# A fused four-layer kernel on eight cores: the order of the calls on every engine ahead of its recurrence

## The chip, the cores and the metric

The kernel runs as one program on 8 cores of one Trainium2 chip. Each core takes two of the 16 batch rows and computes everything for them; the cores exchange nothing. The metric is device time in microseconds of the slowest core. Cores 0 to 3 are one die, cores 4 to 7 the other.

## The reference, cut to what matters

```python
# x: (16, 128, 256), cond: (16, 256), all float32
x = x + L0(x, cond)   # attention over channels: 16 heads of 8 channels, keys of 256 tokens-of-channels masked by cond
x = x + L1(x, cond)   # RMS norm * (1 + scale) + shift, 16 heads of 16, RMS norm of q and k, softmax, o + o @ W_out
x = x + L2(x, cond)   # layer norm, 16 heads of 128, softmax, out_w, gate; layer norm, 256 -> 1024 -> 256 GELU, gate
x = x + L3(cond, x)   # GRU: h0 = cond, 128 steps, each needs the state of the step before
# L0:  Q, K, V = proj(Wq), proj(Wk), proj(Wv)
#      att = softmax(mask(Q K^T / sqrt(8))); y = att V
# L3 step: r, z = sigmoid(i_r + h_r), sigmoid(i_z + h_z); n = tanh(i_n + r * h_n); h = (1 - z) * n + z * h
```

## The kernel before, in words

The kernel is written engine by engine. TensorE (PE), ScalarE (ACT), VectorE (DVE) and GpSimd (POOL) each run a list of calls written out by hand in `phase_attention` (TensorE's from line 599, ScalarE's from 895, VectorE's from 1198, GpSimd's from 1319). Every call waits on semaphores for its inputs and then issues its instructions; an engine never passes a call whose wait is open. So the order in the list decides who stands behind whom. SyncE issues the loads in one order (lines 345 to 358) and is not changed.

- The channel attention (L0) has 32 heads per core. Head n lies in row group n % 4 of TensorE (32 partitions each). `scores_by_query(n)` (L413, four matmul records of 256 columns a head) makes scores whose maximum `channel_maxes(n)` (L1039, VectorE) takes. After 8 maxima `turn_max(f)` (L431) turns them and `add_max(f)` (L1031) adds them to the queries. Then `scores_by_key(n)` (L445) makes the scores again, `channel_exps(n)` (L829, ScalarE) takes the exponential, and `channel_pv(g)` (L461) multiplies four heads by their values. Four banks turn for the scores by query: head n waits for the maximum of head n-4. Three banks turn for the scores by key: head n waits for the exponential of head n-3.
- `project` (L379 to L386) makes queries and keys; the first key product needs the row of the mask that `bias_row` (L1000, L1002) makes on VectorE. `first_k` (L1017) copies the first keys. `values` (L393) makes the values. GpSimd clears the space of the values, `vz` (L1337, 2048 columns), and writes its ones (L1341). Before all that, `warm_up` runs matmuls on a cleared tile (L421).
- `select_sums`, `select` (L473, L483), `channel_recip`, `channel_norm`, `channel_add` (L1047 to L1060) close L0 for each of the two rows. `condition` (L213) with `embedding` and `adaption` (L222 to L253) makes the vectors of scale and shift.
- The token attention (L1) follows for rows c = 0 and 1: `turn_x`, `proj_k`, `proj_q`, `proj_v`, `turn_k`, `turn_q`, `scores` (L555), `turn_p` (L564), `pv` (L581, L585), `out_proj` (L595). Its norms need a power on GpSimd (L1369, L1374, L1379). VectorE's `set_up` (L1074) scales two small columns and waits for all four small loads of `load_l1` (`small_loaded`, 16 * 4).
- The head attention (L2, calls with `h.`): `h.project` (L1506, L1510), `h.scores` (L1522), `h.turn_p` (L1534), `h.pv` (L1547), `h.out_proj` (L1562); then the feed-forward (`f.`): `f.turn_x` (L1768), `f.up` (L1780), `f.down` (L1789), `f.turn_x3` (L1822).
- The recurrence (L2074 and the lines around it) runs 128 steps with late work of the second half tucked in. The change does not touch it.

The wait that `set_up` opens with, and the wait of GpSimd ahead of its clear:

```python
            def set_up():
                dve.wait_ge(m.small_loaded, 16 * 4)
...
            pool.wait_ge(padded, 2)
            c.link(nc.gpsimd.memset(vz, 0.0))
```

Of the kernel before, what the change touches and what calls it, by code (L numbers as in the profile page):

```python
# [12 lines left out]
P = 128  # L13
# [13 lines left out]
PAIR = 2  # L27
# [4 lines left out]
WARM = 3  # L32
# [239 lines left out]
def phase_attention(nc, a, m, sem, out):  # L272
# [69 lines left out]
    with nc.Block() as block:  # L342
# [26 lines left out]
        def _(pe):  # L369
# [242 lines left out]
            for n in range(11, 15):  # L612
                scores_by_query(n)
            for n in range(3):
                scores_by_key(n)
            scores_by_query(15)
            scores_by_query(16)
            scores_by_key(3)
            scores_by_query(17)
            scores_by_key(4)  # L620
            scores_by_query(18)
            scores_by_key(5)
            turn_max(1)
            scores_by_key(6)
            for n in range(19, 22):
                scores_by_query(n)
            for n in range(7, 10):
                scores_by_key(n)
            scores_by_query(22)
            scores_by_query(23)  # L630
            channel_pv(0)
            channel_pv(1)
            for n in range(24, 27):
                scores_by_query(n)
            for n in range(10, 13):
                scores_by_key(n)
            turn_max(2)
            scores_by_query(27)
            channel_pv(2)
            for n in range(28, 32):  # L640
                scores_by_query(n)
            for n in range(13, 18):
                scores_by_key(n)
# [10 lines left out]
            scores_by_key(24)  # L654
            scores_by_key(25)
            channel_pv(4)
            turn_x(0)
            channel_pv(5)
            scores_by_key(26)
# [3 lines left out]
            for n in range(27, 30):  # L663
                scores_by_key(n)
            channel_pv(6)
            scores_by_key(30)
# [20 lines left out]
            proj_q(1)  # L687
            proj_v(1)
            out_proj(0)
            turn_k(1)  # L690
# [7 lines left out]
            turn_p(1, 0)  # L698
            h.scores(0, 0)
            for n in range(3):  # L700
                h.project(0, 1, n)
            scores(1, 2)
            h.project(0, 2, 0)
            scores(1, 3)
            turn_p(1, 1)
            h.scores(0, 1)
            pv(1, 0)
            pv(1, 1)
            turn_p(1, 2)
            h.project(0, 2, 1)  # L710
            h.project(0, 2, 2)
            turn_p(1, 3)
            h.scores(0, 2)
            pv(1, 2)
            pv(1, 3)
            h.turn_p(0, 0)
            h.project(0, 3, 0)
            h.turn_p(0, 1)
            h.pv(0, 0)
            out_proj(1)  # L720
            h.project(0, 3, 1)
            h.project(0, 3, 2)
            h.scores(0, 3)
            h.turn_p(0, 2)
            h.turn_x(1)
            h.pv(0, 1)
            for n in range(3):
                h.project(1, 0, n)
            h.turn_p(0, 3)
            h.scores(1, 0)  # L730
            h.project(1, 1, 0)
            h.pv(0, 2)
            h.project(1, 1, 1)
            h.project(1, 1, 2)
# [6 lines left out]
            h.turn_p(1, 1)  # L741
            h.pv(1, 0)
            h.project(1, 3, 0)
            h.project(1, 3, 1)
            h.out_proj(0, 0)
            h.pv(1, 1)
            h.scores(1, 3)
            h.turn_p(1, 2)
            h.project(1, 3, 2)
            h.pv(1, 2)  # L750
            for n in range(1, 7):
                h.out_proj(0, n)
            h.turn_p(1, 3)
            h.out_proj(0, 7)
            h.out_proj(0, 8)
            h.pv(1, 3)
            for n in range(9, 16):
                h.out_proj(0, n)
# [5 lines left out]
            f.turn_x(0)  # L764
            for n in range(4):
                f.up(n)
# [8 lines left out]
            f.turn_x3(0)  # L775
# [15 lines left out]
        def _(act):  # L791
# [111 lines left out]
            copy_q1(1, 0)  # L903
            copy_q1(1, 1)
            copy_k(1, 1)
# [3 lines left out]
            for n in range(18, 23):  # L909
                channel_exps(n)  # L910
            square(0)
            for n in range(23, 27):
                channel_exps(n)
            square_k(0)
            square_q(0)
            copy_v(0)
            for n in range(27, 32):
                channel_exps(n)
# [10 lines left out]
            square_k(1)  # L929
            square_q(1)  # L930
            copy_v(1)
            exps(1, 0)
            h.copy_v(0, 0)
            copy_pt(1, 0)
            h.exps(0, 0)
            h.copy_v(0, 1)
            exps(1, 1)
            exps(1, 2)
            copy_pt(1, 1)
            exps(1, 3)  # L940
            h.exps(0, 1)
            copy_pt(1, 2)
            copy_pt(1, 3)
            h.copy_pt(0, 0)
            h.copy_v(0, 2)
            h.copy_pt(0, 1)
            h.exps(0, 2)
# [5 lines left out]
            h.copy_pt(0, 3)  # L953
            h.copy_pt(1, 0)
            h.copy_v(1, 1)
            h.exps(1, 1)
# [3 lines left out]
            h.copy_pt(1, 2)  # L960
            h.exps(1, 3)
            preload(1)
            h.copy_v(1, 3)
# [11 lines left out]
        def _(dve):  # L975
# [233 lines left out]
            for n in range(11, 19):  # L1209
                channel_maxes(n)  # L1210
            add_max(1)
            for n in range(19, 26):
                channel_maxes(n)
            add_max(2)
            for n in range(26, 31):
# [15 lines left out]
            inverse_roots(0)  # L1231
            norm_k(0)
            norm_q(0)
# [17 lines left out]
            norm_o(0, 0)  # L1251
# [12 lines left out]
            maxes(1, 0)  # L1264
            h.copy_qk(0, 0)
            h.maxes(0, 0)
            h.recip(0, 0)
            h.copy_qk(0, 1)
            for n in range(1, 4):
                maxes(1, n)  # L1270
            recurrence_set_up()
# [7 lines left out]
            h.maxes(0, 2)  # L1279
            add(1)  # L1280
            h.stats_x(1)
            h.copy_qk(0, 3)
            h.recip(0, 2)
            h.copy_o(0, 0)
            h.norm_x(1)
# [6 lines left out]
            h.copy_qk(1, 1)  # L1292
            h.recip(1, 0)
            h.copy_o(0, 2)
            h.copy_o(0, 3)
            h.maxes(1, 1)
            h.copy_qk(1, 2)
            h.recip(1, 1)
            h.maxes(1, 2)
            h.recip(1, 2)  # L1300
            h.copy_o(1, 0)
            h.copy_qk(1, 3)
            h.maxes(1, 3)
            h.copy_o(1, 1)
            h.copy_o(1, 2)
            h.recip(1, 3)
# [11 lines left out]
        def _(pool):  # L1318
# [17 lines left out]
            pool.wait_ge(padded, 2)  # L1336
            c.link(nc.gpsimd.memset(vz, 0.0))  # L1337
# [969 lines left out]
```

## Time and profile before

| | |
|---|---|
| median of 3 runs | 408.81 us (405.21 to 426.49) |
| the profiled execution | 404.2 us |
| its span (slowest core, 0) | 402.5 us, so 1.7 us lie outside it |
| spans of the eight cores | 400.3 to 402.5 us |
| TensorE busy, of the span | 329.7 us (82%) |
| VectorE busy | 253.5 us (63%) |
| ScalarE busy | 154.7 us (38%) |
| GpSimd busy | 36.4 us (9%) |
| bytes loaded and stored | 17.87 MB |

Matmuls overlap in the array, so a share of busy time on TensorE is not a share of its peak. A "record" below is one matmul instruction as the chip runs it; a float32 matmul leaves two. Times of a stretch count from the start of the span.

### The profile page before, as it was taken

What the parts mean: (1) busy time and instruction counts of PE and PEld (TensorE: products, weight loads), DVE (VectorE), ACT (ScalarE), POOL (GpSimd) and SP (SyncE); (2) the same over time, 40 slices, a digit from 0 to 9 for tenths busy, and PEclk for the clock granted to TensorE, in tenths of its full rate; (3) what the DMA queues carried; (4) which work ended last, traced back from release to release, by engine and by line L of the source; (5) the groups of instructions that cost most, each with busy time, mean ns of one, the idle gap of its engine ahead of it and who ended that gap; (6) DMA issues with size and microseconds to landing.
All of it is one profiled execution on the core that took longest, in us unless ns stands there. A gap on an engine that the chain in (4) does not pass through costs nothing.

```text
span 402.5 us, 18182 instructions; the slowest of 8 cores (400.3 to 402.5 us)
## 1 busy us (share of the span) xinstructions
PE 329.7 (82%) x8130; PEld 256.7 (64%) x8130; DVE 253.5 (63%) x915; ACT 154.7 (38%) x619; POOL 36.4 (9%) x68
## 2 busy tenths in 40 slices
PE   7999999769999999989868888656677676788763
PEld 3677655557888999877656766445455555566653
DVE  6576647554464432247687667767777777777775
ACT  2253555404533424343446444333333333333332
POOL 6300000231021121100012210000000000000000
PEclk9699999999999999999999999999999999999999
DMA  6999323920010000000000000000000000000000
GB/s 152 290 229 306 93 76 80 310 80 2 2 28 2 2 0 2 2 2 6 4 5 3 5 4 4 3 5 4 3 5 3 7 3 3 5 4 3 24 4 11
DMA packets 12819, 17.87 MB, mean 44 GB/s; under 512 B 3459, under 2 KB 8131, under 8 KB 12740
## 3 DMA queue, kind: packets, MB, share of 16 engines
q1 hardware_dynamic: 12148, 16.47, 14.6%
q8 instruction: 64, 1.05, 1.1%
q10 hardware_dynamic: 592, 0.23, 0.2%
q14 instruction: 15, 0.12, 0.1%
HBM read 16.17 MB, written 0.26 MB: 41 GB/s over the span
## 4 chain that ended last, share of the span: by engine, by line
PE 57%; DVE 35%; issue 5%; POOL 1%; ACT 1%; DVEq 0%; ACTq 0%
PE ps L2074 16%; DVE cond_w L2231 8%; DVE cond_w L2236 8%; DVE cond_w L2229 7%; PE ps L1506 7%; DVE cond_w L2239 6%; DVE cond_w L2234 5%; PE ps L445 3%; PE ps L1510 3%; PE ps L1562 3%; PE ps L413 3%; PE ps L461 2%; PE ps L555 2%; PE ps L1547 2%; PE ps L1522 2%
## 5 line engine op out<-in xcount | busy, mean ns | idle before, releaser
L2074 PE MATMUL ps<-w_hh,cond_w 128*2 128x64 f32 (+2 forms) x6144 | 109.9, 219 | 56.6 <-DVE cond_w L2239 54.5
L2074 PEld LDWEIGHTS ps<-w_hh,cond_w 128*2 128x2 f32 (+2 forms) x6144 | 86.2, 87 | 81.1 <-DVE cond_w L2239 80.8
L2155 ACT ACTIVATE cond_w<-cond_w 128x4 f32<-128x4 f32 x128 | 26.6, 207 | 125.7 <-DVE cond_w L2229 125.7
L2229 DVE STREAM_TRANSPOSE cond_w<-ps 128x64 f32<-128x64 f32 x128 | 32.2, 251 | 51.4 <-PE ps L2074 51.3
L2231 DVE STREAM_TRANSPOSE cond_w<-ps 128x64 f32<-128x64 f32 x128 | 38.2, 298 | 0.0
L2236 DVE STREAM_TRANSPOSE cond_w<-cond_w 128x64 f32<-128x64 f32 x128 | 37.5, 293 | 0.2 <-ACT cond_w L2157 0.2
L2069 PE MATMUL ps<-gi,window 128*128 128x128 f32 (+1 forms) x188 | 33.4, 300 | 0.0
L1506 PE MATMUL ps<-work,big 128*128 128x128 f32 x256 | 30.8, 276 | 1.7 <-DVE cond_w L1166 0.8
L2159 ACT ACTIVATE cond_w<-cond_w 128x8 f32<-128x8 f32 x128 | 26.7, 209 | 13.1
L1506 PEld LDWEIGHTS ps<-work,big 128*128 128x128 f32 x256 | 29.7, 192 | 2.7 <-issue 1.5
L2157 ACT ACTIVATE cond_w<-ps 128x64 f32<-128x64 f32 x128 | 28.6, 223 | 0.2 <-PE ps L2074 0.2
L2069 PEld LDWEIGHTS ps<-gi,window 128*128 128x128 f32 x188 | 24.5, 190 | 6.0 <-issue 2.0
L1039 DVE TENSOR_REDUCE work<-ps 128x2 f32<-128x512 f32 x32 | 20.1, 686 | 10.6 <-PE ps L413 10.6
L2234 DVE TENSOR_TENSOR_SCAN cond_w<-cond_w 128x12 f32<-128x12 f32 x128 | 23.4, 183 | 4.4
L2239 DVE TENSOR_TENSOR_SCAN cond_w<-cond_w 128x12 f32<-128x12 f32 x128 | 23.4, 183 | 4.4
L829 ACT ACTIVATE big<-ps 128x512 f32<-128x512 f32 x32 | 17.4, 597 | 16.6 <-PE ps L445 13.4
L445 PE MATMUL ps<-big 32*128 32x256 f32 x128 | 17.0, 394 | 0.7 <-ACT big L829 0.7
L1562 PE MATMUL ps<-work,ring 128*128 128x128 f32 x128 | 17.2, 281 | 0.0
L1562 PEld LDWEIGHTS ps<-work,ring 128*128 128x128 f32 x128 | 15.3, 191 | 1.0 <-issue 0.2
L1600 ACT ACTIVATE work<-ps,cols 128x128 f32<-128x128 f32 x32 | 11.3, 368 | 10.6 <-DVE cols L1697 10.6
L413 PE MATMUL ps<-big 32*128 32x256 f32 x128 | 15.1, 433 | 0.0
L1510 PE MATMUL ps<-big,work 128*128 128x512 f32 x32 | 15.1, 593 | 0.0
(221 smaller groups left out, 429.6 us busy)
## 6 DMA issues: line engine op xcount, KB each, us to landing
big<-in_L_cond_qkv_w SPq DMA_DIRECT2D x8, 768.0 KB, 10.8
ring<-in_L_cond_out_w SPq DMA_DIRECT2D x1, 2048.0 KB, 11.2
ring<-in_L_cond_ffn_w SPq DMA_DIRECT2D x2, 1024.0 KB, 13.7
cond_w<-in_L_cond_ada_w SPq DMA_DIRECT2D x1, 1536.0 KB, 9.5
w_qkv<-in_L_cond_W_qkv SPq DMA_DIRECT2D x1, 768.0 KB, 8.2
w_ih<-in_L_cond_W_ih SPq DMA_DIRECT2D x1, 768.0 KB, 12.2
w_hh<-in_L_cond_W_hh SPq DMA_DIRECT2D x4, 192.0 KB, 8.2
cond_w<-in_L_cond_W_emb SPq DMA_DIRECT2D x1, 512.0 KB, 4.9
```

Source lines behind the costliest of these rows:

```text
L413: mm = nc.tensor.matmul(bank(A_BANK(n), q * D, (q + 1) * D), q1[group(j), b, s, q * P:(q + 1) * P], kk[group(j), b, s, v], start=True, sto ...
L445: mm = nc.tensor.matmul(bank(S_BANKS[n % RING0], k * D, (k + 1) * D), kk[group(j), b, s, v, k * P:(k + 1) * P], q2[group(j), b, s], start= ...
L1506: mm = nc.tensor.matmul(bank(at, h * P, (h + 1) * P), s.wqkv[:, g, k, part, h * P:(h + 1) * P], s.x1T[:, k], start=(k == 0), stop=(k == KT ...
L1562: mm = nc.tensor.matmul(bank(s.AB[c][k], k * P, (k + 1) * P), s.wo[:, h, k * P:(k + 1) * P], s.oT[:, :, c, h], start=(h == 0 and (k == 0 o ...
L2069: mm = nc.tensor.matmul(m.ps[:, s.at(g, t), 0:s.gi[:, c, f].free_size()], m.window[:, B * at:B * at + P], s.gi[:, c, f], start=True, stop= ...
L2074: return nc.tensor.matmul(m.ps[SLAB * j:SLAB * j + B * (place(t)[1] + 1), s.at(g, t), 0:w.free_size()], state, w, tile_position=(0, SLAB * ...
L2157: nc.scalar.activation(s.z_rows, s.bank(s.Z, t), ACT.Sigmoid).then_inc(s.z_rows_s, 1)
L2229: v.transpose(spread(s.r_cols), s.bank(s.R, t)).then_inc(s.r_turned, 1)
L2231: v.transpose(third(0), s.bank(s.HID, t)).then_inc(s.pair_s, 1)
L2234: v.tensor_tensor_scan(s.npre, s.rz, s.thirds[:, s.own(t, 3 * COLS)], 0.0, ALU.mult, ALU.add).then_inc(s.npre_s, 1)
L2236: v.transpose(z_cols, s.z_rows).then_inc(s.nz_s, 1)
L2239: v.tensor_tensor_scan(s.states[:, STRIDE * (t + 2) - 1:STRIDE * (t + 2) - 1 + 3 * COLS], s.z3[:, s.own(t, 3 * COLS)], s.triples(t), 0.0, ...
```

## The change

TensorE, ScalarE and VectorE get another order of the same calls ahead of the recurrence. GpSimd waits for both halves of VectorE's first keys (`k_first`) before it clears `vz`. The warm-up runs 512, 512 and 256 columns in place of three times 512. No call is added or dropped, and nothing in a call changes but the warm-up's.

What the prediction speaks of, from the diff (the moves inside the head attention are cut to a few):

```diff
-WARM = 3
+WARM = (512, 512, 256)
...
-                for _ in range(WARM):
-                    nc.tensor.matmul(bank(Y_BANK), yraw[:, 0:P], yraw, start=True, stop=True)
+                for n in WARM:
+                    nc.tensor.matmul(bank(Y_BANK, 0, n), yraw[:, 0:P], yraw[:, 0:n], start=True, stop=True)
...
             project(0, 1)
-            for n in range(4):
-                scores_by_query(n)
             values()
-            for n in range(4, 7):
+            for n in range(7):
                 scores_by_query(n)
...
             turn_max(2)
             scores_by_query(27)
+            scores_by_query(28)
+            scores_by_key(13)
+            scores_by_key(14)
             channel_pv(2)
-            for n in range(28, 32):
-                scores_by_query(n)
-            for n in range(13, 18):
-                scores_by_key(n)
+            scores_by_key(15)
+            scores_by_query(29)
+            scores_by_query(30)
+            scores_by_key(16)
+            scores_by_query(31)
+            scores_by_key(17)
             channel_pv(3)
             for n in range(18, 21):
                 scores_by_key(n)
+            select_sums(0)
             condition(0)
             turn_max(3)
-            select_sums(0)
-            select(0)
             for n in range(21, 24):
                 scores_by_key(n)
+            select(0)
             condition(1)
...
             pv(0, 0)
+            turn_p(0, 2)
+            turn_x(1)
             pv(0, 1)
-            turn_p(0, 2)
             turn_p(0, 3)
-            turn_x(1)
...
             proj_k(1)
-            proj_q(1)
             proj_v(1)
             out_proj(0)
+            proj_q(1)
...
             f.turn_x(0)
+            f.turn_x3(0)
             for n in range(4):
                 f.up(n)
...
# ScalarE
+            square(1)
             exps(0, 3)
-            square(1)
...
             f.modulate()
+            f.copy_x3(0, 0)
             for n in range(8):
                 f.gelu(n)
             preload(2)
-            f.copy_x3(0, 0)
             f.copy_x3(0, 1)
...
# VectorE
-            for n in range(11, 19):
+            for n in range(11, 15):
+                channel_maxes(n)
+            set_up()
+            for n in range(15, 20):
                 channel_maxes(n)
             add_max(1)
...
             h.set_up()
-            set_up()
-            channel_maxes(31)
-            embedding()
             add_max(3)
             channel_recip(0)
             channel_norm(0)
             channel_add(0)
             mean_x(0)
             norm_x(0)
+            embedding()
+            modulate(0)
             adaption()
-            modulate(0)
...
             channel_add(1)
-            recip(0, 0)
             mean_x(1)
             norm_x(1)
             modulate(1)
+            recip(0, 0)
+            norm_o(0, 0)
             recip(0, 1)
...
# GpSimd
             pool.wait_ge(padded, 2)
+            pool.wait_ge(k_first, PAIR)
             c.link(nc.gpsimd.memset(vz, 0.0))
```

## Rows read from the trace of the kernel before

**Rows 1.** The page's fourth part: the chain that ended last, by engine.

```profile
PE 57%; DVE 35%; issue 5%; POOL 1%; ACT 1%; DVEq 0%; ACTq 0%
```

**Rows 2.** Spans of the cores with the mean granted clock of TensorE.

```profile
core 0: 402.5 us, clock 0.991
core 1: 400.4 us, clock 0.993
...
core 4: 402.0 us, clock 0.989
core 5: 400.3 us, clock 0.993
```

**Rows 3.** Windows, core 0: busy per engine, then granted clock, DMA share, GB/s.

```profile
13.00:17.00 4.00, 4.00 (x27) 3.12 (x28) 1.90 (x4) 1.25 (x4) 0.34 (x1) 0.55 1.00 285
...
100.00:110.00 10.00, 10.00 (x95) 8.04 (x94) 4.43 (x14) 5.97 (x24) 0.00 (x0) 1.00 0.01 2
```

**Rows 4.** The same view on core 2, one stretch.

```profile
83.00:86.00 3.00, 3.00 (x16) 3.00 (x16) 0.84 (x2) 0.00 (x0) 1.15 (x1) 0.50 0.05 21
```

**Rows 5.** Timeline of core 5's start: start, length, engine, line; in brackets the idle before.

```profile
1.52 4.71 PE L421 MATMUL ps<-work 128*128 128x512 f32 x6 [1.52 <-DVE work L1021]
...
8.37 0.67 PE L385 MATMUL ps<-big 128*128 128x256 f32 x2 [1.70 <-issue]
...
11.28 1.17 PE L413 MATMUL ps<-big 32*128 32x256 f32 x16
12.38 1.16 PE L393 MATMUL ps<-work,X 128*128 128x128 f32 x8
...
5.94 1.82 DVE L1000 TENSOR_SCALAR work<-work 1x256 f32<-1x256 f32 x1
...
8.19 0.37 DVE L1000 TENSOR_SCALAR work<-work 1x256 f32<-1x256 f32 x1
...
12.44 0.69 DVE L1039 TENSOR_REDUCE work<-ps 128x2 f32<-128x512 f32 x1 [1.87 <-PE ps L413]
```

**Rows 6.** Timeline of core 0: GpSimd's large clear.

```profile
6.04 1.81 POOL L1337 MEMSET big<- 128x2048 f32 x1 [1.55 <-ACT big L797]
```

**Rows 7.** Chain of core 5 in order of time: start, length, what.

```profile
26.40 0.57 PE ps L431 x16
...
34.51 1.05 PE ps L413 x4
...
40.79 1.00 PE ps L461 x16
...
61.67 1.91 PE ps L555 x4
...
75.50 2.91 POOL cols L1374
...
80.71 5.31 PE ps L1506 x32
```

**Rows 8.** Timeline of core 5: a run of maxima, and of exponentials.

```profile
22.47 4.88 DVE L1039 TENSOR_REDUCE work<-ps 128x2 f32<-128x512 f32 x8 [1.36 <-PE ps L413]
...
23.34 1.57 ACT L829 ACTIVATE big<-ps 128x512 f32<-128x512 f32 x3 [0.73 <-PE ps L445]
```

**Rows 9.** Core 1: the last small load, microseconds to landing, and its issue.

```profile
cols<-in_col_L_cond_ffn_b SPq DMA_DIRECT2D x1, 4.0 KB, 12.2
...
16.26 0.67 SPq L269 DMA_DIRECT2D cols<-in_col_L_cond_ffn_b  x1
```

**Rows 10.** Core 4: the same two.

```profile
cols<-in_col_L_cond_ffn_b SPq DMA_DIRECT2D x1, 4.0 KB, 10.3
...
16.97 0.85 SPq L269 DMA_DIRECT2D cols<-in_col_L_cond_ffn_b  x1
```

**Rows 11.** Core 5's first step of the recurrence.

```profile
173.63 1.08 PE L2074 MATMUL ps<-w_hh,cond_w 128*2 128x64 f32 x48
```

**Rows 12.** Chain of core 0 near the recurrence: the turn of x3.

```profile
171.92 0.22 PE ps L1822 x2
```

More of the change, by code:

```diff
@@ L611, in _ @@
             project(1, 1)
-            for n in range(11, 15):
+            for n in range(11, 14):
                 scores_by_query(n)
@@ L662, in _ @@
             proj_v(0)
-            for n in range(27, 30):
+            for n in range(28, 31):
                 scores_by_key(n)
             channel_pv(6)
-            scores_by_key(30)
             scores_by_key(31)
@@ L698, in _ @@
             turn_p(1, 0)
+            scores(1, 2)
+            scores(1, 3)
             h.scores(0, 0)
-            for n in range(3):
-                h.project(0, 1, n)
-            scores(1, 2)
+            h.project(0, 1, 0)
+            h.project(0, 1, 1)
+            turn_p(1, 1)
+            h.project(0, 1, 2)
             h.project(0, 2, 0)
-            scores(1, 3)
-            turn_p(1, 1)
-            h.scores(0, 1)
+            h.project(0, 2, 1)
+            turn_p(1, 2)
             pv(1, 0)
             pv(1, 1)
-            turn_p(1, 2)
-            h.project(0, 2, 1)
+            h.scores(0, 1)
+            turn_p(1, 3)
+            pv(1, 2)
             h.project(0, 2, 2)
-            turn_p(1, 3)
-            h.scores(0, 2)
-            pv(1, 2)
             pv(1, 3)
@@ L717, in _ @@
             h.project(0, 3, 0)
+            h.scores(0, 2)
+            out_proj(1)
+            h.pv(0, 0)
             h.turn_p(0, 1)
-            h.pv(0, 0)
-            out_proj(1)
             h.project(0, 3, 1)
             h.project(0, 3, 2)
-            h.scores(0, 3)
-            h.turn_p(0, 2)
             h.turn_x(1)
             h.pv(0, 1)
+            h.turn_p(0, 2)
+            h.scores(0, 3)
             for n in range(3):
                 h.project(1, 0, n)
+            h.scores(1, 0)
             h.turn_p(0, 3)
-            h.scores(1, 0)
-            h.project(1, 1, 0)
             h.pv(0, 2)
-            h.project(1, 1, 1)
-            h.project(1, 1, 2)
+            for n in range(3):
+                h.project(1, 1, n)
             h.scores(1, 1)
@@ L740, in _ @@
             h.scores(1, 2)
-            h.turn_p(1, 1)
-            h.pv(1, 0)
             h.project(1, 3, 0)
             h.project(1, 3, 1)
-            h.out_proj(0, 0)
+            h.pv(1, 0)
+            h.turn_p(1, 1)
+            h.scores(1, 3)
+            h.project(1, 3, 2)
             h.pv(1, 1)
-            h.scores(1, 3)
             h.turn_p(1, 2)
-            h.project(1, 3, 2)
-            h.pv(1, 2)
-            for n in range(1, 7):
+            for n in range(5):
                 h.out_proj(0, n)
             h.turn_p(1, 3)
-            h.out_proj(0, 7)
-            h.out_proj(0, 8)
+            h.pv(1, 2)
+            for n in range(5, 8):
+                h.out_proj(0, n)
             h.pv(1, 3)
-            for n in range(9, 16):
+            for n in range(8, 16):
                 h.out_proj(0, n)
@@ L908, in _ @@
             copy_y(0)
-            for n in range(18, 23):
+            for n in range(18, 24):
                 channel_exps(n)
             square(0)
-            for n in range(23, 27):
+            for n in range(24, 27):
                 channel_exps(n)
@@ L915, in _ @@
             square_q(0)
+            for n in range(27, 31):
+                channel_exps(n)
             copy_v(0)
-            for n in range(27, 32):
-                channel_exps(n)
+            channel_exps(31)
             copy_y(1)
@@ L953, in _ @@
             h.copy_pt(0, 3)
+            h.exps(1, 1)
+            h.copy_v(1, 1)
             h.copy_pt(1, 0)
[L955 to L956 removed]
             h.exps(1, 2)
@@ L1264, in _ @@
             maxes(1, 0)
+            maxes(1, 1)
             h.copy_qk(0, 0)
             h.maxes(0, 0)
+            h.copy_qk(0, 1)
             h.recip(0, 0)
[L1268 to L1271, printed above, removed]
+            maxes(1, 2)
+            maxes(1, 3)
             h.maxes(0, 1)
@@ L1279, in _ @@
             h.maxes(0, 2)
+            recurrence_set_up()
             add(1)
             h.stats_x(1)
+            h.norm_x(1)
+            h.copy_o(0, 0)
+            h.recip(0, 2)
             h.copy_qk(0, 3)
-            h.recip(0, 2)
-            h.copy_o(0, 0)
-            h.norm_x(1)
             h.modulate(1)
```

67 lines of the change are left out of this document (34 added, 33 removed).

## The prediction

> **What bounds the kernel now.** I read the spans of the cores first, since the slowest one is the time. Core 0 takes 402.5 us, core 4 402.0, cores 1 and 5 400.4 and 400.3 [rows 2]. The chain that ended last is TensorE's for 57% and VectorE's for 35% [rows 1]; VectorE's share is mostly the recurrence, which isn't touched and begins at 173.63 on core 5 [rows 11]. So only what lies ahead of that counts, and the windows split it in three. From about 90 us on TensorE is full (10.00 of 10.00 us in each such window [rows 3]): a new order can't shorten that, only break it. Between 12 and 62 us TensorE is the path, but it waits in its list for maxima and exponentials. Around 80 us it waits for VectorE and GpSimd.
>
> The cores differ by the granted clock. Core 0 alone has 0.55 in 13 to 17 us, nearly the lower level of 1.2 GHz; core 2 has 0.50 in 83 to 86 us [rows 3, 4]. Core 0 ends 2.2 us behind core 5 [rows 2]; I read that distance as the price of such a spell. So a saving has to arrive on the slowest core, and I walk core 5, which ran clean at the start, and then add what the others bear.
>
> **How the walk is made.** Four heads in four row groups take 1.17 us on TensorE, one head alone 1.05 [rows 5, 7]: a head costs a whole slot unless its neighbours in the list lie in other row groups. A maximum takes 4.88 / 8 = 0.61, an exponential 1.57 / 3 = 0.52 [rows 8]; a turn of maxima 0.57, a product with values 1.00 [rows 7]. I place the new list by these and by the waits in the code.
>
> **The start.** The first `bias_row` step took 1.82 us, the same step 0.37 two microseconds later [rows 5]; the long one lies within GpSimd's clear of 1.81 us [rows 6]. With the clear behind `first_k` that is 1.45 us off the path to L385, which stood idle for 1.70 [rows 5]. It moves from 8.37 to 6.92. The shorter warm-up (6 records in 4.71 us, the last 512 columns' two halved: at the lower clock 0.87 each, so 0.87 less at most [rows 5]) hides in the same wait: it ends before the padded weights are there, so I give it nothing, with 0 and 0.4 us as its bounds. Then `values` (1.16 [rows 5]) stands ahead of the first scores. So VectorE's first maximum, 12.44 before, comes at 12.44 - 1.45 + 1.1 = about 12.0. Of 1.45 us, 0.4 arrive, the rest goes into work that came later before. The clear then runs from 9.2 to 12.1 beside idle VectorE. If it collides with the first maxima it costs up to 0.1; the copies of the values that need it wait till 12.2 instead of for TensorE, no loss.
>
> **The channel heads.** VectorE sets the pace up to head 26, at 0.61 a maximum, so no order gains there: `turn_max(2)` comes 0.5 us earlier than before. From there to `channel_pv(3)` before: head 27 alone at 34.51, a product, heads 28 to 31, keys 13 to 15, keys 16 and 17 behind exponentials, and `channel_pv(3)` at 40.79: 6.3 us [rows 7]. In the new list (27, 28, key 13, 14), (15, 29, 30, 16) and (31, 17) lie in distinct row groups: three slots and a product, 4.0 us. The gain grows to 2.8. From `channel_pv(3)` to the first token scores (61.67 before [rows 7], 19.9 us less the product) three moves count: `select_sums(0)` ahead, `embedding` with its four steps off the way of `add_max(3)`, `channel_pv(5)` ahead of `turn_x(0)`; ScalarE's exponentials become the next wait there. Placed by hand this takes 18.6 us: 1.2 more, so 4.0 in all. It is bounded by 0 (the exponentials were late anyway) and 2.5.
>
> **The token attention.** `square(1)` ahead of `exps(0, 3)` and `recip(0, 0)` behind `modulate(1)` bring `norm_x(1)` a microsecond earlier, but `exps(0, 3)` then comes later and with it `turn_p(0, 3)` and `pv(0, 3)`, which stand ahead of `proj_k(1)`: nothing is won, 0.2 lost. Behind `proj_k(1)` lies GpSimd's power, 2.91 us [rows 7], unchanged, and `h.pow_x(0)` queues behind it. `proj_q(1)` behind `out_proj(0)` is covered by that power. `h.project` starts at 76.9 for 80.71 [rows 7]: 3.8 gained.
>
> **The full stretch and the end.** I went through each wait of the new list from `scores(1, 0)` to `f.turn_x(0)`; every input is there at least 0.4 us before its turn, the tightest being `h.turn_p(1, 3)`, with the table load of ScalarE ahead of its feeders. So 0, with -1.5 and +0.5 as bounds. `f.turn_x3(0)` leaves the chain of `f.down`, 0.22 us [rows 12], for a place where TensorE waits for the modulation. Sum on core 5: 0.4 + 2.4 + 1.2 - 0.2 + 0.2 = 4.0 us.
>
> **The wait that moves forward.** `set_up` stood behind maximum 30, near 39 us, and now stands behind maximum 14. It waits for all four small loads. On core 1 the last is issued at 16.26 and lands 12.2 us later, at 28.5; on core 4 at 16.97 + 10.3 = 27.3 [rows 9, 10]. VectorE comes there when maximum 14 is done: maximum 11 began at 22.47 [rows 8], so at 22.0 in the new list, and four of 0.61 end at 24.5. So it stands still for 4.0 us on core 1 and 2.8 on core 4. Behind it queue maxima 15 to 18, which free TensorE's banks, and `turn_max(1)` and all heads behind that; VectorE sets the pace there, so I let the delay pass in full. Core 1: 400.4 - 4.0 + 4.0 = 400.4. Core 4: 402.0 - 4.0 + 2.8 = 400.8. Core 0: 402.5 - 4.0 with its slow clock = 398.5, and 2.2 less without. The slowest is 400.8, 1.7 less than before, so 404.2 becomes 402.5.
>
> The profiled execution lay 4.6 us under the median of 408.81. Whether the next median carries that distance I can't know; I take half of it: 402.5 + 2.3 = 404.8.
>
> **One rule against the change.** On core 5 the clock rose within the warm-up: 6 records in 4.71 us are less than six at 0.87 [rows 5]. A shorter warm-up may leave it low. The Trainium skill, "TensorE: Matmul & The Clock Gate" (Part 1), says that the low clock is the default, that activity lifts it, and that the moment varies between runs of one kernel. By it alone a core could run its projections and first heads at 1.2 GHz, as core 0 did; on core 4 that would make the sum 2.2 higher. The row speaks for less risk, not more: the idle time of 1.70 behind the warm-up [rows 5] shrinks to under 0.4, so the work goes on where it paused before. The case is a part of the slow rival below.
>
> **The rivals.**
> - *The small loads are in time, or the wait is absorbed.* For it: landing differs from core to core, so it may from run to run. Against it: both cores of [rows 9, 10] are over 2 us too late, and TensorE's banks are all behind that wait. Then the slowest core is core 4's 402.0 - 4.0 = 398.0, 4.5 less than before: 399.7 for the profiled kind, 402.0 with the same half distance. Chance 0.25.
> - *Slower than before.* Place: `set_up` on the core that also has the slow clock. Price: core 4's 402.0 - 4.0 plus a delay; it decides from 4.5 us on, that is if the last load lands after 29.0. With core 1's 12.2 us to landing on core 4 it is 29.2 and the delay 4.7; add a stretch at the low clock, 2.2, since TensorE stands idle for 4 us first: 402.0 - 4.0 + 4.7 + 2.2 = 404.9, 2.4 over, so 406.6, and 411.2 with the whole distance. Chance 0.15. To pass 2% it needs both powers of this and a broken full stretch (1.5): 0.04.
> - *The order wins more.* The bounds above (0.4, 2.5, 0.5) all at their better end, loads in time and no core with the slow clock: 4.0 + 0.4 + 1.3 + 0.5 on core 5's 400.3, so 400.3 - 6.2 = 394.1, in time 395.8, and 398.1 with the half distance. Chance 0.12.
> - The forecast, 404.8: 0.48.
>
> **How the numbers follow.** 2% of 408.81 is 8.2 us, about what a measurement can tell here. The range runs from 397, between the two ends of the last rival, to the slow one's 411. Faster by over 2% needs the last rival or a kernel before that again lies high: 0.1. Slower 0.04, the rest 0.86.
>
> **What would show it.** In the new profile: L1000 at 0.4 twice; the first maximum near 12.0; on some cores an idle time of VectorE ahead of L1074 that ends on a DMA, 2 to 4 us; `channel_pv(3)` near 38 on a core without that; `h.project` near 77; the windows from 90 us full. I am wrong if the delay is absorbed, if heads in distinct row groups don't overlap when they mix scores by query and by key, or if the full stretch shows holes.

## The result and the profile after

The changed kernel takes 412.66 us (median of 5 executions, 411.69 to 419.42). The kernel before takes 405.21 over its five executions. The ratio is 1.0199 with a 95% interval of 1.0139 to 1.026: some 2% slower, by an interval that reaches from 1.4% to 2.6%. The forecast was 404.8 us, within 2% of the 408.81 us that the kernel before had then, with 397 to 411 as its range; the result lies outside it. Where cores are counted below, executions in which a core passed 425 us are left out, as a whole die was disturbed in them.

The spans of the cores in the profiled execution (413.2 us) split in three kinds (those of before are in [rows 2]):

```profile
core 0: 410.9 us, clock 0.962
core 1: 399.2 us, clock 0.993
core 2: 408.5 us, clock 0.981
core 3: 398.1 us, clock 0.994
core 4: 400.5 us, clock 0.994
core 5: 410.3 us, clock 0.959
core 6: 397.4 us, clock 0.993
core 7: 411.5 us, clock 0.962
```

Cores 3 and 6 are 2.2 and 2.9 us ahead of the best core of before. So the new order does win there. Three cores at 410.3 to 411.5 end over 12 us behind core 3, and the slowest is the time. The chain of the slowest core shows none of this; its shares are nearly those of [rows 1]:

```profile
PE 57%; DVE 35%; issue 4%; DMA 1%; POOL 1%; ACT 1%; ACTq 0%; DVEq 0%
```

The granted clock does. Windows of core 0 after, with the columns of [rows 3]:

```profile
12.00:14.00 2.00, 1.32 (x9) 1.23 (x10) 2.00 (x4) 0.79 (x4) 1.49 (x7) 1.00 0.95 277
14.00:15.00 1.00, 1.00 (x7) 0.47 (x4) 1.00 (x3) 0.00 (x0) 0.72 (x4) 0.82 0.66 76
15.00:16.00 1.00, 1.00 (x4) 0.82 (x4) 1.00 (x2) 0.00 (x0) 0.89 (x2) 0.50 0.44 157
...
34.00:42.00 8.00, 8.00 (x60) 4.68 (x61) 3.11 (x6) 2.28 (x4) 0.00 (x0) 0.50 0.94 297
...
45.00:46.00 1.00, 1.00 (x16) 0.67 (x16) 0.00 (x0) 0.00 (x0) 0.00 (x0) 0.82 0.01 2
```

The last column but two is the clock. It falls within 14 to 15 us and stays at 0.50, the 1.2 GHz level, to 45 us. TensorE counts as fully busy in that time (8.00 of 8.00 from 34 to 42 us), but the window holds 60 matmul records where core 3 at full clock has 115:

```profile
34.00:42.00 8.00, 8.00 (x115) 5.20 (x117) 4.78 (x11) 5.22 (x11) 0.00 (x0) 1.00 0.38 107
```

What stands ahead of the fall is in the timeline of core 0's TensorE (start, length, line, count, idle before):

```profile
1.52 3.83 PE L421 MATMUL ps<-work 128*128 128x512 f32 x6 [1.52 <-DVE work L1026]
...
9.59 1.16 PE L393 MATMUL ps<-work,X 128*128 128x128 f32 x8
10.68 1.17 PE L413 MATMUL ps<-big 32*128 32x256 f32 x16
12.68 2.37 PE L413 MATMUL ps<-big 32*128 32x256 f32 x12 [0.84 <-DVE work L1044]
14.98 1.22 PE L379 MATMUL ps<-X,big 128*128 128x256 f32 x2
```

The values (L393) come first. Then four heads, then TensorE is idle for 0.84 us until VectorE has taken the first maximum and freed the bank, then three heads one at a time, in 2.37 us. Below, the 0.84 us are called the hole, and hole and three heads together the thin stretch. Before, the values lay between heads 3 and 4 [rows 5] and there was no such hole.

Core 3 has the same list and the same hole (0.83), and keeps the clock through all of the channel attention. Its start and VectorE's steps on it answer to [rows 5]:

```profile
1.52 4.63 PE L421 MATMUL ps<-work 128*128 128x512 f32 x6 [1.52 <-DVE work L1026]
...
5.78 0.28 DVE L1005 TENSOR_SCALAR work<-work 1x256 f32<-1x256 f32 x1
...
6.80 1.02 PE L385 MATMUL ps<-big 128*128 128x256 f32 x2
...
9.49 1.81 POOL L1345 MEMSET big<- 128x2048 f32 x1 [5.00 <-DVE big L1022]
...
12.32 4.28 DVE L1044 TENSOR_REDUCE work<-ps 128x2 f32<-128x512 f32 x7 [2.96 <-PE ps L413]
```

The `bias_row` step takes 0.28 in place of 1.82 us, L385 starts at 6.80 without a wait, and the first maximum comes at 12.32 [rows 5]. Core 3's chain in order of time, and its first step of the recurrence, answer to [rows 7, 11]:

```profile
38.70 1.00 PE ps L461 x16
...
58.89 1.98 PE ps L555 x4
...
73.23 2.91 POOL cols L1382
78.41 5.60 PE ps L1514 x32
...
171.53 1.08 PE L2082 MATMUL ps<-w_hh,cond_w 128*2 128x64 f32 x48
```

Against [rows 7, 11], core 3 is 2.1 us ahead at `channel_pv(3)`, 2.8 at the token scores, 2.3 at the power and at `h.project`, 2.1 at the recurrence. The forecast had 2.8, 4.0, 3.8, 3.8 and 4.0.

The third kind of core is one that waits in `set_up`. Core 2's VectorE, and its last small load (issue, and microseconds to landing), beside [rows 9, 10]:

```profile
18.91 0.72 SPq L269 DMA_DIRECT2D cols<-in_col_L_cond_ffn_b  x1
...
cols<-in_col_L_cond_ffn_b SPq DMA_DIRECT2D x1, 4.0 KB, 12.9
...
31.88 0.15 DVE L1079 TENSOR_SCALAR cols<-cols 128x1 f32<-128x1 f32 x1 [6.22 <-DMA cols<-in_col_L_cond_ffn_b]
```

VectorE is idle for 6.22 us, TensorE behind it for 5.79, and the clock falls for its own part; windows of core 2:

```profile
26.00:30.00 4.00, 1.03 (x14) 0.62 (x9) 0.00 (x0) 1.61 (x3) 0.00 (x0) 1.00 1.06 169
...
34.00:38.00 4.00, 4.00 (x24) 3.15 (x28) 2.37 (x5) 0.96 (x2) 0.00 (x0) 0.50 1.07 325
```

On core 4 the same wait is 2.48 us, on core 1 it is 0.59, and the clock stays at 1.00 in the 30 us behind it:

```profile
27.19 0.15 DVE L1079 TENSOR_SCALAR cols<-cols 128x1 f32<-128x1 f32 x1 [2.48 <-DMA cols<-in_col_L_cond_ffn_b]
```

### The profile page after: what moved, and what is told of

It is laid out like the page before. It is cut to its first block, busy times and chain, and to the rows that moved or that the text cites. A ratio compares the mean times of both kernels' runs of the same rounds, so it can differ in the third digit from the quotient of the medians.

```text
span 411.5 us, 18183 instructions; the slowest of 8 cores (397.4 to 411.5 us)
## 1 busy us (share of the span) xinstructions
PE 340.0 (83%) x8130; PEld 261.9 (64%) x8130; DVE 252.3 (61%) x915; ACT 154.6 (38%) x619; POOL 36.3 (9%) x68
## 4 chain that ended last, share of the span: by engine, by line
PE 57%; DVE 35%; issue 4%; DMA 1%; POOL 1%; ACT 1%; ACTq 0%; DVEq 0%
PE ps L2082 15%; DVE cond_w L2239 8%; DVE cond_w L2244 7%; DVE cond_w L2237 7%; PE ps L1514 7%; DVE cond_w L2247 5%; DVE cond_w L2242 5%; PE ps L413 5%; PE ps L445 3%; PE ps L1518 3%; PE ps L1570 3%; PE ps L461 2%; PE ps L555 2%; PE ps L1530 2%; PE ps L1555 2%
## 5 line engine op out<-in xcount | busy, mean ns | idle before, releaser
L413 PE MATMUL ps<-big 32*128 32x256 f32 x128 | 23.8, 543 | 0.8 <-DVE work L1044 0.8
L445 PE MATMUL ps<-big 32*128 32x256 f32 x128 | 24.1, 478 | 0.0
L413 PEld LDWEIGHTS ps<-big 32*128 32x128 f32 x128 | 15.7, 256 | 5.8 <-issue 4.5
L445 PEld LDWEIGHTS ps<-big 32*128 32x128 f32 x128 | 16.4, 228 | 3.3 <-issue 1.3
```

The costliest lines, as they stand in the source:

```text
L413: mm = nc.tensor.matmul(bank(A_BANK(n), q * D, (q + 1) * D), q1[group(j), b, s, q * P:(q + 1) * P], kk[group(j), b, s, v], start=True, sto ...
L445: mm = nc.tensor.matmul(bank(S_BANKS[n % RING0], k * D, (k + 1) * D), kk[group(j), b, s, v, k * P:(k + 1) * P], q2[group(j), b, s], start= ...
```

## The experiments

Four theories. **T1**: the shorter warm-up lets the clock fall. **T2**: the values moved ahead of the first heads do it, by the thin stretch that they leave. **T3**: the clear's new place and the earlier start do it. **T4**: `set_up`'s wait is what costs.

Which cores fall differs from one execution to the next, so each kernel is read by all its cores. The times are medians over all executions, and the median core is that of the counted ones. A filler is a matmul of the size of the values' whose result nobody reads. The kernel before has 592 counted cores in 74 executions: 5 above 408 us, median core 401.2.

| run | edit | time, us | ratio to before (95%) | cores above 408 | median core |
|---|---|---|---|---|---|
| changed kernel | | 412.66 | 1.0199 (1.0139 to 1.026) | 15 of 40 | 400.9 |
| a_warm | long warm-up | 412.18 | 1.0179 (1.0131 to 1.0228) | 18 of 48 | 403.2 |
| a_values | values back | 406.27 | 1.0043 (1.0012 to 1.0073) | 0 of 96 | 400.1 |
| a_setup | set_up back | 412.90 | 1.0176 (1.0118 to 1.0234) | 10 of 40 | 397.8 |
| a_clear | clear back | 419.44 | 1.0358 (1.0305 to 1.0411) | 40 of 48 | 415.7 |
| a_vs | values, set_up back | 398.63 | 0.9875 (0.9815 to 0.9934) | 0 of 48 | 396.4 |
| a_fill | 4 fillers | 407.22 | 1.0009 (0.9961 to 1.0057) | 2 of 80 | 398.7 |
| b_values | before, values first | 416.54 | none given | 8 of 24 | 406.6 |
| b_clear | before, clear later | 402.59 | 0.9933 (0.9895 to 0.9971) | 0 of 72 | 400.1 |
| a_fs | 4 fillers, set_up back | 400.08 | 0.9891 (0.9819 to 0.9963) | 0 of 32 | 397.6 |
| a_vsw | a_vs, long warm-up | 398.77 | 0.9839 (0.9785 to 0.9894) | 0 of 48 | 396.7 |
| a_vsc | a_vs, clear back | 408.57 | 0.9998 (0.994 to 1.0055) | 5 of 80 | 401.4 |
| b_setup | before, set_up forward | 408.06 | 1.0079 (1.0037 to 1.012) | 4 of 80 | 401.6 |
| b_warm | before, short warm-up | 411.29 | 1.0163 (1.0093 to 1.0233) | 4 of 32 | 405.2 |
| a_vscw | a_vsc, long warm-up | 400.50 | 0.9936 (0.9888 to 0.9984) | 0 of 72 | 398.0 |
| a_half | 2 fillers | 411.58 | 1.0133 (1.0023 to 1.0243) | 5 of 32 | 398.5 |

**a_warm.**

```diff
-WARM = (512, 512, 256)
+WARM = (512, 512, 512)
```

Expected: 

> The changed kernel with the warm-up of before (512, 512, 512 columns). In the changed kernel the cores that keep the full clock end at 397 to 399 us, and 2 to 4 of the 8 cores per run fall to 0.50 near 15 us and end at 409.7 to 411.5. Theory 1 (the shorter warm-up makes the granted clock fall): at most one core per run above 408, time near 402. Theory 2 (the values moved ahead of the first heads leave a thin stretch and a hole of 0.84 us): as the changed kernel, 2 to 4 cores per run above 408, 411 to 413. Theory 3 (GpSimd's clear and the earlier start) and theory 4 (the wait of set_up): as theory 2.

18 of 48 cores still fall. T1 is out for the changed kernel.

**a_values.**

```diff
-            values()
-            for n in range(7):
-                scores_by_query(n)
+            for n in range(4):
+                scores_by_query(n)
+            values()
+            for n in range(4, 7):
+                scores_by_query(n)
```

Expected: 

> The changed kernel with the values back between heads 3 and 4. Theory 2 (this move makes the clock fall): hardly a core above 408, time 400 to 404, set by the cores that wait in set_up. Theory 1 (warm-up): 2 to 4 cores per run above 408, 411 to 413. Theory 3 (clear): the same as theory 1. In every case the start loses what the move won: the first maximum about 1 us earlier than in the changed kernel, as the scores no longer stand behind the values.

No core of 96 is above 408, where 15 of 40 were. T2 holds. The time, 406.27, misses the 400 to 404: what is left is dearer than I thought. Core 2 of this run kept the clock through the channel attention:

```profile
9.74 1.17 PE L413 MATMUL ps<-big 32*128 32x256 f32 x16
10.83 1.16 PE L393 MATMUL ps<-work,X 128*128 128x128 f32 x8
11.92 2.05 PE L413 MATMUL ps<-big 32*128 32x256 f32 x12
...
10.90 4.28 DVE L1046 TENSOR_REDUCE work<-ps 128x2 f32<-128x512 f32 x7 [1.87 <-PE ps L413]
```

The values cover the wait for the first maximum, there is no hole, and the first maximum is at 10.90 against 12.32. That is 1.4 us, of which 0.34 were there before the values: core 3's last L386 starts at 9.45, this core's at 9.11. So values first costs about 1.1 us even where no clock falls.

**a_setup.**

```diff
-            for n in range(11, 15):
-                channel_maxes(n)
-            set_up()
-            for n in range(15, 20):
+            for n in range(11, 20):
                 channel_maxes(n)
...
             h.set_up()
+            set_up()
```

Expected: 

> The changed kernel with set_up behind maximum 31 and h.set_up, so that VectorE's maxima do not stand behind the four small loads. Theories 1 to 3 (the clock falls near 15 us, long before set_up's place at 24 us): still 2 to 4 cores per run at 409.7 to 411.5, time 411 to 413, but no core between 400 and 408. Theory 4 (the wait is what costs): no core above 400 other than by chance, time near 399 to 400.

10 of 40 cores still fall near 15 us and hold the time at 412.9. But none lies between 404 and 408, the median core is 397.8, and every core outside the fall but one (402.8) ends by 398.7: the middle kind of core is gone. T4 is real and hidden behind T2.

**a_clear.**

```diff
             pool.wait_ge(padded, 2)
-            pool.wait_ge(k_first, PAIR)
             c.link(nc.gpsimd.memset(vz, 0.0))
```

Expected: 

> The changed kernel with GpSimd's clear where it was, ahead of VectorE's first keys: the first bias_row step takes 1.82 us again and the start comes 1.4 us later. Theory 3 (the earlier start, or the copies of the values that come later, make the clock fall): at most one core per run above 408, time near 402 to 404. Theories 1 and 2: 2 to 4 cores per run above 408, 411 to 413.

Neither: 419.44, with 40 of 48 cores above 408. Without the clear's new place the other parts cost 3.6%. T3 is out, its sign was wrong. The fall has another place here, near 8 us, where TensorE waits behind the warm-up for the `bias_row` step that the clear delays. Core 3, span 416.7, whose windows then show 0.50 up to 50 us:

```profile
8.40 1.19 PE L385 MATMUL ps<-big 128*128 128x256 f32 x2 [1.86 <-issue]
```

**a_vs.** The diffs of a_values and a_setup together.

Expected: 

> The changed kernel with two parts undone: the values back between heads 3 and 4, and set_up behind maximum 31. With the values back alone no core of 96 ended above 408 us, but cores between 400 and 407 were left, with a second low clock near 26 to 34 us behind an idle TensorE. If that second spell comes from set_up's wait (theory 4), every core now ends at 395.7 to 398 and the time is about 399 to 400, 4 to 5 less than before. If it comes from the new order of the heads itself, cores at 400 to 405 stay and the time stays at 405 to 406.

398.63 us, 46 of 48 cores within 395.7 to 397.2, the other two at 401.5 and 401.7. The one in the profile (core 4) has a low clock between 9 and 17 us, another place. So the second spell, near 26 to 34 us, is `set_up`'s. This is 3.4% under the changed kernel's 412.66.

**a_fill.**

```diff
             values()
-            for n in range(7):
+            for n in range(4):
+                scores_by_query(n)
+            for i in range(2 * B):
+                nc.tensor.matmul(bank(Y_BANK, i * P, (i + 1) * P), row(m.X, i // 2)[:, i % 2 * P:(i % 2 + 1) * P], w3[:, 2],
+                                 start=True, stop=True)
+            for n in range(4, 7):
                 scores_by_query(n)
```

Expected: 

> The changed kernel with its order kept, values first, and four matmuls more of the same shape as the values (128 rows, 128 columns, into a bank that nobody reads then) between heads 3 and 4. It computes nothing new. If the clock falls because the stretch behind the values holds only heads in row groups and a hole (theory 2 as a matter of density), no core ends above 408 and the time is 405 to 408, set by set_up's wait. If the place of the values matters by what hangs on them (the copies of the values beside the first maxima), 2 to 4 cores per run still end above 408: 411 to 413.

2 of 80 cores above 408, where 15 of 40 were and none was expected, with work added that computes nothing. Core 2 of its profile has no hole (L606 is the fillers):

```profile
12.09 1.16 PE L606 MATMUL ps<-work,X 128*128 128x128 f32 x8
13.18 2.05 PE L413 MATMUL ps<-big 32*128 32x256 f32 x12
```

So it is not what hangs on the values, but the stretch that TensorE is left with when they are gone.

**b_values.** The diff of a_values turned round, on the kernel before.

Expected: 

> The kernel before with one part of the change: the values ahead of the first heads. The clear stays ahead of the first keys, as in the run with the clear back, where 40 of 48 cores ended above 408. If the place of the values is enough by itself (theory 2): most cores at 415 to 420, time 418 to 421. If it needs the rest of the new order to turn bad: hardly a core above 408, time 404 to 406.

416.54 (412.36 to 429.51; 415.26 without the execution left out), 8 of 24 cores above 408. The one move turns the kernel before bad too, though neither forecast of its time holds. Five of the eight profiled cores fall near 16 us or in the heads behind it, but the clock is back near 31 us, and the four that fall at 16 end at 406.0 to 407.3. Windows of core 0:

```profile
14.00:18.00 4.00, 3.95 (x17) 2.71 (x17) 3.49 (x6) 0.00 (x0) 0.00 (x0) 0.82 1.02 353
18.00:26.00 8.00, 7.26 (x40) 3.93 (x40) 2.81 (x5) 1.21 (x3) 0.86 (x2) 0.50 1.03 228
...
30.00:34.00 4.00, 4.00 (x59) 3.34 (x57) 3.54 (x7) 3.02 (x6) 0.00 (x0) 0.97 1.01 324
```

So the thin stretch starts a fall in either kernel, but the clock is low until 31 us here and until 43 to 46 in the changed kernel. a_warm and a_setup, with the other parts back one by one, stay low until 43 to 46 too, and a_clear until 48 to 50. What is left for the difference is the new order of the heads; that is by elimination, no run changes it alone.

**b_clear.** The wait on `k_first` alone, on the kernel before.

Expected: 

> The kernel before with one part of the change: GpSimd's clear behind VectorE's first keys. The forecast had 1.45 us off the path to the first key product; without the values in front, they should arrive in full: the best cores at 399.0 in place of 400.2, no core above 408, time 402.5 to 403.5. If the clear only collides with the maxima instead: best cores at 400.2, time 404.

402.59, the best tenth of its cores at or under 398.8 (400.0 before), none of 72 above 401.9. The gain arrives, 1.2 of the 1.45 us.

**a_fs.** The diffs of a_fill and a_setup together.

Expected: 

> Values first and four filler matmuls between heads 3 and 4, as in the run before, and set_up moved back behind maximum 31. It computes nothing new. Cores of the run with the filler ended at 404 to 408 in 17 of 80 cases. If those are set_up's wait (theory 4), they are gone: every core at 396.5 to 399, time 399 to 401. If they are a rest of theory 2 (the filler's place is too early or it is too small), they stay: time 405 to 408.

400.08, no core above 402.7. With fillers the values may stand first; it costs 1.2 us on the median core (397.6 against 396.4), and the cores at 404 to 408 were `set_up`'s.

**a_vsw.** a_vs with the diff of a_warm.

Expected: 

> The best kernel so far (values and set_up back) with the warm-up of before, 512 columns three times. The forecast valued the shorter one at 0 to 0.4 us. If it hides in the wait for the padded weights: best cores at 395.7 to 396.5 as with the short one, time 398.3 to 398.7, and with luck fewer cores at 401.5 (2 of 48 before). If the path runs through it: best cores 0.4 to 0.9 later, time 399 to 399.4.

398.77 and no core above 398.2. On the median core the long warm-up costs 0.3 us (396.7 against 396.4), within the forecast's 0 to 0.4. This run has no core like a_vs's two at 401.5 and 401.7; that may be luck. It is 1.6% faster than before (interval 1.1 to 2.2%), and the intervals of its ratio and a_vs's overlap: neither is shown to be the faster.

**a_vsc.** a_vs with the diff of a_clear.

Expected: 

> The best kernel so far with GpSimd's clear ahead of VectorE's first keys again. If the clear's place gives its 1.45 us in full once the values do not stand in front: best cores at 397.1 to 397.9, time 399.9 to 400.3, or more where the first projections run at the low clock. If it gives only the 0.4 of the forecast: 396.2 to 396.9, time 399. The spell at the low clock after the warm-up (0.50 near 10 to 16 us on core 0 of before) should return on some cores, each 2 us or more late.

408.57, far above both forecasts of its time, with 5 of 80 cores above 408 and a median core 5.0 us later than in a_vs. In its profiled execution six of eight cores ran at 0.50 in part of 8 to 18 us. The low end is at 397.3.

**b_setup.** On the kernel before:

```diff
-            for n in range(11, 19):
+            for n in range(11, 15):
+                channel_maxes(n)
+            set_up()
+            for n in range(15, 19):
                 channel_maxes(n)
...
             h.set_up()
-            set_up()
```

Expected: 

> The kernel before with one part of the change: set_up behind maximum 14. The forecast had a delay of 2.8 us on core 4 and 4.0 on core 1 that arrives in full, so 402 to 404.4 for the spans of such cores and 404 to 406 for the time. If a second spell of the low clock hangs on every wait of over 2 us (theory 4 as the changed kernel's core 2 shows it): late cores at 405 to 411, time 408 to 411. If the wait is absorbed: as before, 403.5 to 405.

408.06, in the range of the second spell. VectorE of core 6, and windows of it:

```profile
27.90 0.15 DVE L1074 TENSOR_SCALAR cols<-cols 128x1 f32<-128x1 f32 x1 [3.01 <-DMA cols<-in_col_L_cond_ffn_b]
...
26.00:30.00 4.00, 1.49 (x21) 0.74 (x18) 2.10 (x6) 0.96 (x2) 0.00 (x0) 0.80 0.87 227
30.00:34.00 4.00, 4.00 (x32) 3.99 (x35) 2.79 (x5) 0.92 (x2) 0.00 (x0) 0.50 0.98 297
34.00:38.00 4.00, 4.00 (x36) 1.88 (x34) 1.31 (x2) 0.94 (x3) 0.00 (x0) 0.50 0.94 302
```

Its token scores start 6.9 us behind those of core 2 of the same run, which has no low clock at all and a span of 400.1:

```profile
68.59 1.98 PE L555 MATMUL ps<-cond_w,gi 128*128 128x512 f32 x4
...
61.66 1.55 PE L555 MATMUL ps<-cond_w,gi 128*128 128x512 f32 x3
```

So 3.0 us are the wait and 3.9 the low clock behind it. The other 1.7 us of core 6's span of 408.7 come later, with a second low clock (0.57 from 86 to 94 us). `set_up` hasn't its place there, and seven of the eight cores of before have one near 80 us too.

**b_warm.** The diff of the warm-up alone, on the kernel before.

Expected: 

> The kernel before with one part of the change: the shorter warm-up (512, 512, 256 columns). Before has its idle time of 1.70 us behind the warm-up; a shorter warm-up makes that hole longer by up to 0.87. If the warm-up has a share in the clock (theory 1, in the presence of that hole): most cores at 401.5 to 406 with 0.50 in some stretch of 8 to 18 us, where of 176 cores of before a quarter was under 400.3; time 404 to 407. If it has none: spans as before, time 403.5 to 405.5.

411.29, more than expected: 17 of 32 cores at 404 to 408 and 4 above. Core 1 of it, TensorE's start, then one later window:

```profile
1.52 4.26 PE L421 MATMUL ps<-work 128*128 128x512 f32 x6 [1.52 <-DVE work L1021]
...
7.91 0.67 PE L385 MATMUL ps<-big 128*128 128x256 f32 x2 [1.69 <-issue]
8.51 1.08 PE L386 MATMUL ps<-work 33*128 33x256 f32 x2
...
18.00:26.00 8.00, 7.26 (x45) 3.88 (x43) 3.88 (x7) 1.20 (x3) 0.86 (x2) 0.50 1.12 203
```

The idle time is 1.69, that of before [rows 5]. Less work ahead of the same hole is enough: the clock falls near 8.7 us (L386 takes 1.08). Three projections and the values stand right behind the fall, and it lasts to 33 us all the same (the values take 2.08 us from 14.71 on); on four other cores it ends at 19.

**a_vscw.** a_vsc with the diff of a_warm.

Expected: 

> The changed kernel with values, set_up and clear back and the long warm-up: of the start nothing of the change is left. With the short warm-up a quarter of the cores was under 400.3, the median at 401.4, and 5 of 80 above 408. If the shorter warm-up had caused that: best cores at 397.5 to 398.5, three quarters of all under 400, none above 408, time 400 to 403. If it comes from the clear's place alone: the same spread as with the short one, 404 to 408.

400.50, median core 398.0, 68 of 72 cores at or under 400. So the 408.57 of a_vsc was the shorter warm-up together with the clear in its old place. With the long warm-up, the clear's place is worth 1.3 us on the median core (398.0 against a_vsw's 396.7). And this kernel has nothing left of the change at the start and at `set_up`: it gives the rest of the order alone. The best tenth of its cores is at or under 397.6, that of before at 400.0: 2.4 us, where the forecast's terms for that rest make 3.6.

**a_half.** a_fill with `range(2)` for `range(2 * B)`.

Expected: 

> The changed kernel, values first, with two filler matmuls in place of four between heads 3 and 4. The changed kernel had 15 of 40 cores above 408, the one with four fillers 2 of 80. If the clock goes by how dense the stretch is (theory 2): between these, 5 to 25% of the cores above 408, and a time of 407 to 412 that varies from run to run. If any dense matmul there is enough: as with four, 405 to 408. If only the full size helps: as the changed kernel, 411 to 413.

5 of 32, between 2 of 80 and 15 of 40, at 411.58, as theory 2 by density has it; with 32 cores the step from 15 of 40 is not firm. Two of the profiled cores fell near 15 us, with an idle time of only 0.20 left. Core 3:

```profile
12.57 2.23 PE L413 MATMUL ps<-big 32*128 32x256 f32 x12 [0.20 <-DVE work L1049]
```

## Why the prediction was wrong

**The step that failed** is the one on the clock: "The row speaks for less risk, not more: the idle time of 1.70 behind the warm-up [rows 5] shrinks to under 0.4, so the work goes on where it paused before." The hole behind the warm-up did close (no idle time on core 3, 0.30 and 0.33 us on core 0). I did not look for the hole that opens. It can be read from [rows 5] and the ring of four banks: head 4 needs the first maximum, which begins 1.2 us behind the first heads and lasts 0.69. Before, the values' 1.16 us filled just that wait. Moved ahead, they leave 12.44 + 0.69 - 12.38 = 0.75 idle; 0.84 was measured. a_values, a_fill and b_values show that the thin stretch decides whether the clock falls near 15 us. What it meant for the sum: the slowest core was to end at 400.8 us, and it ended at 411.5.

The rule that I weighed and set aside (the Trainium skill, "TensorE: Matmul & The Clock Gate", Part 1: activity lifts the clock, and the moment varies between runs) was set aside too soon for the warm-up as well: b_warm shows an effect where the clear is early, a_warm none where it is late. The same page of the Trainium skill, "A second HAM failure mode: psum-queue depth-cycling", says that micro-idle times between groups of matmuls while banks are cycled can make the clock oscillate. The trace agrees in part: the clock falls where TensorE waits 0.84 us for a bank, but once, not to and fro. The Trainium skill, same page, "Loop structure matters more than you think", says that a copy by VectorE doesn't break the clock, in a loop whose next matmuls follow at once. Here they can't: they need the bank that VectorE's maximum frees, and the clock falls on 3 of 8 profiled cores.

**The price of a spell** was taken as 2.2 us, the distance from core 0 of before to core 5. It is 2.65 at the token scores (the timeline has 64.25 against 61.60), as core 5 was not clean further on: its clock is 0.57 from 80 to 84 us, and cores without any low clock end at 399.6 to 400.2 in b_setup and b_warm. Above all, a price from one place was used in another. Core 0's spell ended at 16.5 us. In the changed kernel all three cores that fell at 15 us stay low for 27 to 31 us: 410.9 against 398.1 for core 0, or 12.8 us. It is not the kind of matmul alone that ends a spell: in b_warm's core 1 projections and values did not, in b_values the clock came back among heads of 32 rows. What in the new order of the heads draws it out, no run separates.

**The start.** 1.45 us off the path was right in size: a_values' first maximum is at 10.90 for 12.44. The forecast let 0.4 of it arrive behind the values, and on core 3 0.1 did, as its first projections took longer (L385 1.02 for 0.67).

**The heads to `channel_pv(3)`.** Forecast 2.4 us, measured 2.0 (from 12.32 to 38.70, against 12.44 to 40.79). From there to the token scores: forecast 1.2, measured 0.7. Heads in distinct row groups do overlap when they mix scores by query and by key (115 records in the 8 us from 34 on, against 91 on core 5 of before). Placed by hand, both terms came out too good.

**The token attention.** Forecast 0.2 lost, measured 0.5 (19.52 us from token scores to `h.project`, against 19.04). **The full stretch** stays whole: 93.1 us from `h.project` to the recurrence against 92.9, so 0.2 lost where 0 and the 0.2 won by `turn_x3` stood.

**The wait in `set_up`.** On core 4 it is 2.48 us for a forecast of 2.8, and it arrives nearly in full (400.5 against core 3's 398.1). On core 1 0.59 for 4.0, as the load landed in 9.6 us, not 12.2. On core 2 6.22. That the late core changes from run to run was said only in the rival. That the wait starts a low clock was kept for that rival at 2.2; b_setup's core 6 measures 3.9.

**The warm-up** was valued at 0 to 0.4 us by its path, which a_vsw confirms with 0.3. By the clock it is worth far more where a hole follows: 1.6% in b_warm. In the changed kernel the clear's new place pays for it.

**The distance to the median.** The 2.3 us that were added for the next median had no row behind them. The kernel before came out at 405.21 in place of 408.81, and at 403.5 to 405.6 beside the experiments. Without this term the forecast would have been 402.5, further off.

**The rivals.** The slow one, a core with a wait in `set_up` and a low clock, describes core 2 (408.5). But the slowest cores are of the other kind, which it did not name, and at 406.6 to 411.2 it was too cheap. The time that the forecast's sum gives, 4.0 us on core 5, is what a_vs has: 395.9 to 396.6 on seven of its eight profiled cores, for 400.3. That agreement is luck in part: a_vs has not the two moves that the forecast charged with 1.1 and with 2.8 to 4.0, and the terms of the order came out at 2.4 in place of 3.6.

What stays open: how much of the fall is the hole and how much the thin heads beside it. The fillers change both; a_half's two fallen cores show only that 0.20 us of idle time there can be enough.

## What to carry to other kernels

When a call is moved out of a wait that it filled, work out the wait again and ask what TensorE's clock does with it; here a hole under a microsecond, with thin work beside it, cost 12 us on the cores that fell. Take no price for a low clock from another place or another order: after a fall near 15 us it was some 5 us in b_values and 12.8 in the changed kernel. Judge such a change by the cores of many executions, since the same list ran clean on one core and fell on the next.

## What the hardware showed that was not expected

- A full busy time does not mean a full clock. TensorE was busy in 8.00 of 8.00 us at the clock of 0.50, with matmuls of 32 rows in row groups, and the clock stayed low for 30 us.
- In the changed kernel's profile the cores that fell at 15 us are those whose warm-up was short (L421 in 3.83, 3.97 and 4.07 us), which I read as a clock that rose within it; those with 4.62 to 4.64 kept the clock there. In a_vs cores with 3.85 and 3.92 keep it there too, in a_fill those with 3.80, 3.90 and 4.06. So the moment of the rise seems to bear on which cores a thin stretch catches. In a_half one core with 4.10 ran clean and ones with 4.05 and 4.15 fell, so this mark is a rough one.
- The clock column misses a low clock at the start. Core 1 of a_clear has 1.00 there and a mean of 0.993, but its matmuls take the long time from the warm-up to 51 us, and its span is the longest of the eight:

```profile
core 1: 419.0 us, clock 0.993
...
7.50 1.22 PE L379 MATMUL ps<-X,big 128*128 128x256 f32 x2 [1.34 <-ACT big L801]
```

- Two parts that each do harm or good alone need not add up: the shorter warm-up costs 1.6% with the early clear and nothing with the late one.
- GpSimd's clear of 2048 columns (5.80 to 7.61 us on core 5 of before) lies over the one-row VectorE step of 1.82 us [rows 5]; in b_clear, where only the clear's place differs, the step takes 0.28.
- The same 4 KB load landed 7.4 to 12.9 us behind its issue on the eight cores of one execution.
